# Cross-attention and ternary FFN: query norms to ScalarE, one plane copy to VectorE, clamped ternary weights

## The edit

1. The query norm goes from one VectorE operation over 128x512 to four ScalarE copies of 128x128 with a per-partition scale, placed ahead of the exponentials. The key norm stays with VectorE.
2. The copy of the turned upper plane (`home_p_hi`) goes to VectorE for head 0 of a pair; head 1 stays with ScalarE, and is copied one trip sooner in its loop.
3. A plane of `P16` is now 256 contiguous columns for each query tile, where it was two pieces of 128 columns. `PTh` and `PTl` take that order, and the attention matmul reads its moving operand in two pieces.
4. Ternary weights: in place of two compares (`wpos`, `wneg`), a subtraction and a multiplication, VectorE makes the limits plus and minus the scale, clamps each group between them, and compares the weight with its clamped value; GpSimd multiplies the mask by the clamped value.
5. The order of work within a trip of the loop changes on VectorE, ScalarE and GpSimd, ternary chunks run in other trips, and the layer norms and residual turns of some batches too.

```diff
@@ -91,9 +91,10 @@
...
                for u in range(2)]
         gsum = sb("gsum", [P, CG])
+        lim = sb("lim", [P, 2 * CG])
         gsr = [sb(f"gsr{i}", [P, CG], bf16) for i in range(2)]
-        wpos = [sb(f"wpos{i}", [P, CG, GROUP], bf16) for i in range(2)]
-        wneg = [sb(f"wneg{i}", [P, CG, GROUP], bf16) for i in range(2)]
+        big = [sb(f"big{i}", [P, CG, GROUP], bf16) for i in range(2)]
+        clamped = [sb(f"clamped{i}", [P, CG, GROUP], bf16) for i in range(2)]
         wt = Wor[:, 0:H // 2, :].rearrange(flat3).bitcast(bf16).rearrange("p (n k) -> p n k", k=GROUP)
         w1b = wt[:, 0:NG // 2, :].rearrange(flat3).rearrange("p (j d) -> p j d", j=HT)
@@ -120,18 +121,15 @@
...
         Pr = [sb(f"Pr{u}", [P, QT, SKV]) for u in range(2)]
         P16 = [sb(f"P16{u}", [P, 2 * KT * QT * P], fp16) for u in range(2)]
-        PTh = [sb(f"PTh{u}", [P, KT, SQ], f32r) for u in range(2)]
-        PTl = [sb(f"PTl{u}", [P, KT, SQ], f32r) for u in range(2)]
+        PTh = [sb(f"PTh{u}", [P, QT * KT, P], f32r) for u in range(2)]
+        PTl = [sb(f"PTl{u}", [P, QT * KT, P], f32r) for u in range(2)]
         Oh = [sb(f"Oh{u}", [P, SQ], f32r) for u in range(2)]
         Ol = [sb(f"Ol{u}", [P, SQ], f32r) for u in range(2)]
...
 
         def plane(u, part, t):
-            v = P16[u][:, :].rearrange("p (h k t c) -> p h k t c", h=2, k=KT, t=QT)
-            return v[:, part, :, t, :]
-
-        def tile_p(u, t):
-            return Pr[u][:, t, :].rearrange("p (k c) -> p k c", k=KT)
+            n = (part * QT + t) * SKV
+            return P16[u][:, n:n + SKV]
 
         def kept(place, n):
@@ -301,10 +300,10 @@
...
 
         X_CALLS = [(0, bT[0])] + [(b % B, bT[1]) for b in range(1, 2 * B - 1)] + [(B - 1, bO)]
-        X_AT = {4: 2, 8: 3, 16: 4, 24: 5, 28: 6, 30: 7}
-
-
-        LN_AT = {2: (1, 2), 5: (2, 3), 6: (3, 4), 10: (0, 5), 18: (1, 6), 26: (2, 7)}
+        X_AT = {4: 2, 8: 3, 16: 4, 26: 5, 28: 6, 30: 7}
+
+
+        LN_AT = {2: (1, 2), 5: (2, 3), 9: (3, 4), 10: (0, 5), 18: (1, 6), 26: (2, 7)}
 
         CTX_AT = {6: 1, 11: 2, 19: 3}
@@ -329,7 +328,7 @@
...
 
 
-        T_AT = {i: c for c, i in enumerate([4, 5, 6, 7, 10, 11, 12, 13, 14, 15, 18, 19, 20, 21, 22, 23])}
+        T_AT = {i: c for c, i in enumerate([5, 6, 7, 10, 11, 12, 13, 14, 15, 18, 19, 20, 21, 22, 23, 24])}
 
         block = es.enter_context(nc.Block())
@@ -402,7 +401,7 @@
...
                 if i == 17:
                     turn_w(0)
-                if i == 25:
+                if i == 26:
                     turn_w(1)
             for n in range(T4 // 2):
@@ -453,7 +452,7 @@
...
                     gp.wait_ge(pt_land[u], 16 * n)
                 for t in range(QT):
-                    last = gp.tensor_scalar(plane(u, 0, t), tile_p(u, t), rs[u][:, t:t + 1], UNIT,
+                    last = gp.tensor_scalar(plane(u, 0, t), Pr[u][:, t, :], rs[u][:, t:t + 1], UNIT,
                                             ALU.mult, ALU.mult)
                 last.then_inc(hi_done[u], 1)
@@ -492,10 +491,8 @@
...
                 if c == 0:
                     gp.wait_ge(ww_done, PAIRS)
-                gp.tensor_tensor(wpos[p][:, :, :], wpos[p][:, :, :], wneg[p][:, :, :], ALU.subtract).then_inc(t_dif, 1)
-                gp.wait_ge(t_dif, c + 1)
-                gp.tensor_tensor(wt[:, CG * c:CG * (c + 1), :], wpos[p][:, :, :],
-                                 gsr[p][:, :].unsqueeze(2).broadcast_to([P, CG, GROUP]), ALU.mult).then_inc(t_done, 1)
+                gp.tensor_tensor(wt[:, CG * c:CG * (c + 1), :], big[p][:, :, :], clamped[p][:, :, :],
+                                 ALU.mult).then_inc(t_done, 1)
 
             def key_norms(n):
@@ -542,11 +539,12 @@
...
                 if pair(i + 1):
                     split_p_hi(i + 1, 0)
+                if pair(i):
+                    home_p_lo(i, 1)
+                if pair(i + 1):
                     split_p_hi(i + 1, 1)
                 if i + 4 < PAIRS:
                     split_q_hi(i + 4)
-                if pair(i):
-                    home_p_lo(i, 1)
                 if i in LN_AT:
                     ln_rstd(LN_AT[i][1], LN_AT[i][0])
@@ -630,6 +628,13 @@
...
                                           bias=nb[u][:, t:t + 1], scale=1.0, accum_out=su[u][:, t:t + 1])
                 last.then_inc(exp_done[u], 1)
+
+            def q_norm(n):
+                act.wait_ge(r_done, n + 1)
+                act.wait_ge(qt_done, n)
+                for j in range(UT):
+                    last = act.activation(qn[:, j, :], bA[:, j * D:(j + 1) * D], ACT.Copy, scale=rr[:, j:j + 1])
+                last.then_inc(qn_done, 1)
 
             def home_p_hi(n, u):
@@ -708,17 +713,17 @@
...
                 if pair(i + 2):
                     square_k(i + 2)
-                if pair(i - 1):
-                    home_p_hi(i - 1, 1)
                 if i in X_AT:
                     x_hi(X_AT[i])
                 if i + 2 in T_AT:
                     ternary(T_AT[i + 2])
+                if pair(i + 2):
+                    q_norm(i + 2)
                 exps(i + 1, 0)
                 if pair(i - 1):
                     o_hi(i - 1, 1)
-                exps(i + 1, 1)
                 if i == -1:
+                    exps(0, 1)
                     ww_hi(0)
                     ww_hi(1)
@@ -727,12 +732,13 @@
...
                 if i == -1:
                     ww_hi(2)
+                else:
+                    exps(i + 1, 1)
                 if i == 0:
                     ww_hi(5)
+                    ww_hi(6)
                 if pair(i):
-                    home_p_hi(i, 0)
-                if i == 0:
-                    ww_hi(6)
+                    home_p_hi(i, 1)
                 if pair(i + 2):
                     k_hi(i + 2)
@@ -743,12 +749,10 @@
...
                 if i + 1 in CTX_AT:
                     ctx_copy(CTX_AT[i + 1])
-            home_p_hi(STEPS - 2, 1)
             relu(0)
             hidden(0)
             relu(1)
             o_hi(STEPS - 2, 1)
-            home_p_hi(STEPS - 1, 0)
             hidden(1)
             home_p_hi(STEPS - 1, 1)
@@ -864,8 +868,10 @@
...
                     pe.wait_ge(wwl_done, PAIRS - 1)
                 for k in range(KT):
-                    last = three(bO[:, u * SQ:(u + 1) * SQ], ch[:, KT * b + k, :], cl[:, KT * b + k, :],
-                                 PTh[u][:, k, :], PTl[u][:, k, :], k == 0, k == KT - 1)
+                    tiles = slice(k, QT * KT, KT)
+                    dst = bO[:, u * SQ:(u + 1) * SQ].rearrange("p (t q) -> p t q", t=QT)
+                    last = three(dst, ch[:, KT * b + k, :], cl[:, KT * b + k, :],
+                                 PTh[u][:, tiles, :], PTl[u][:, tiles, :], k == 0, k == KT - 1)
                 last.then_inc(av_done[u], 1)
 
@@ -1095,8 +1101,6 @@
...
             def q_norm(n):
                 dve.wait_ge(r_done, n + 1)
-                if n >= 1:
-                    dve.wait_ge(qt_done, n)
                 dve.tensor_tensor(qn[:, :, :], bA[:, :].rearrange("p (t d) -> p t d", t=UT),
                                   rr[:, 0:UT].unsqueeze(2).broadcast_to([P, UT, D]), ALU.mult).then_inc(qn_done, 1)
@@ -1106,6 +1110,13 @@
...
                 dve.tensor_tensor(kn[:, :, :], bB[:, :].rearrange("p (t d) -> p t d", t=UT),
                                   rr[:, UT:2 * UT].unsqueeze(2).broadcast_to([P, UT, D]), ALU.mult).then_inc(kn_done, 1)
+
+            def home_p_hi(n, u):
+                dve.wait_ge(pt_land[u], 16 * (n + 1))
+                if n >= 1:
+                    dve.wait_ge(av_done[u], n)
+                dve.tensor_copy(PTh[u][:, :, :].rearrange(flat3),
+                                T16[u][:, 0:KT * QT, :].rearrange(flat3)).then_inc(pth_done[u], 1)
 
             def q_lo(n):
@@ -1136,7 +1147,7 @@
...
                 dve.wait_ge(hi_done[u], n + 1)
                 for t in range(QT):
-                    last = dve.scalar_tensor_tensor(plane(u, 1, t), tile_p(u, t), rs4[u][:, t:t + 1], plane(u, 0, t),
+                    last = dve.scalar_tensor_tensor(plane(u, 1, t), Pr[u][:, t, :], rs4[u][:, t:t + 1], plane(u, 0, t),
                                                     ALU.mult, ALU.subtract)
                 last.then_inc(lo_done[u], 1)
@@ -1163,10 +1174,16 @@
...
             def t_compare(c):
                 w2x = slot(c)
-                scale = gsr[c % 2][:, :].unsqueeze(2).broadcast_to([P, CG, GROUP])
                 dve.wait_ge(t_scr, c + 1)
-                dve.tensor_tensor(wpos[c % 2][:, :, :], w2x, scale, ALU.is_gt)
-                dve.scalar_tensor_tensor(wneg[c % 2][:, :, :], w2x, -1.0, scale, ALU.mult, ALU.is_gt).then_inc(t_pn, 1)
+                dve.tensor_scalar(lim[:, 0:CG], gsr[c % 2][:, :], 1.0, None, ALU.mult)
+                dve.tensor_scalar(lim[:, CG:2 * CG], gsr[c % 2][:, :], -1.0, None, ALU.mult).then_inc(t_lim, 1)
+                dve.wait_ge(t_lim, c + 1)
+                for g in range(CG):
```

(36 more changed lines are left out.)

## What the kernel has to compute

```python
# x (4, 256, 256); ctx (4, 256, 128); 16 heads of D = 128
def attention(hidden, ctx):
    q = (hidden @ Wq).reshape(B, Sq, H, D)
    k = (ctx @ Wk).reshape(B, Skv, H, D)
    v = (ctx @ Wv).reshape(B, Skv, H, D)
    q, k = rmsnorm(q, gq), rmsnorm(k, gk)
    attn = softmax(einsum("bqhd,bkhd->bhqk", q, k) / sqrt(D), axis=-1)
    return einsum("bhqk,bkhd->bqhd", attn, v).reshape(B, Sq, H * D) @ Wo

def ternary_weight(w, group=64):          # one scale for each 64 weights
    wg = w.astype(bfloat16).reshape(-1, group)
    scale = clip(mean(abs(wg), axis=-1, keepdims=True), 1e-8, None)
    return (clip(round(wg / scale), -1, 1) * scale).reshape(w.shape)

def ffn(x):                               # hidden size 1024
    h = square(relu(x @ ternary_weight(W_fc).T))
    return rms_norm(h) @ ternary_weight(W_proj).T

x = x + attention(layernorm(x), ctx)
out = x + ffn(layernorm(x))
```

## Where the time went without the edit

| what | value |
|---|---|
| time, median of 3 | 346.46 us (345.93 to 346.47) |
| profiled execution, its own time | 344.7 us |
| its span | 342.9 us |
| TensorE busy | 300.7 us (88%) |
| VectorE busy | 302.9 us (88%) |
| ScalarE busy | 262.1 us (76%) |
| GpSimd busy | 258.8 us (75%) |
| mean granted TensorE clock | 0.989 of full speed |

### Its profile

One profiled execution on the slowest core, in us unless ns is written; L12 is line 12 of the kernel. 1 busy time (PEld: TensorE's weight loads), 2 busy tenths in 40 slices (PEclk: granted clock), 3 DMA queues, 4 the chain that ended last, 5 costly groups with the idle time before them and its releaser, 6 DMA issues.

```text
span 342.9 us, 7984 instructions
## 1 busy us (share of the span) xinstructions
PE 300.7 (88%) x2309; PEld 283.4 (83%) x2309; DVE 302.9 (88%) x714; ACT 262.1 (76%) x1052; POOL 258.8 (75%) x415
## 2 busy tenths in 40 slices
PE   7878879788989889799998898999988998879995
PEld 6866879788878889788898897888988997768894
DVE  3569997999999899999998999999999999756975
ACT  3867767777867889788888797888877886575862
POOL 4576687767998878888889788888987988453672
PEclk9999998999999999999999999999999998999999
DMA  6964382273333533333333635333338333510003
GB/s 190 361 217 107 57 237 66 61 185 62 62 63 62 64 62 63 62 64 62 65 63 61 125 62 63 62 63 62 64 62 124 63 62 66 91 31 2 1 0 124
DMA packets 82283, 29.36 MB, mean 86 GB/s; under 512 B 72512, under 2 KB 81728, under 8 KB 82240
## 3 DMA queue, kind: packets, MB, share of 16 engines
q1 hardware_dynamic: 81952, 28.85, 39.3%
q10 hardware_dynamic: 288, 0.00, 0.0%
HBM read 9.96 MB, written 1.05 MB: 32 GB/s over the span
## 4 chain that ended last, share of the span: by engine, by line
DVE 41%; issue 18%; PE 14%; ACT 10%; POOL 9%; DMA 7%; SPq 0%; POOLq 0%; ACTq 0%; DVEq 0%
DVE P L1139 11%; DVE nb L1122 5%; DMA Wvr<-P 4%; DVE kl L1116 3%; ACT Pr L630 3%; DVE wneg L1169 2%; DMA Wqr<-in_L_xattn_Wq 2%; DVE kn L1107 2%; DVE Ol L1084 2%; DVE qn L1100 2%; PE bS L1008 2%; ACT kh L623 2%; POOL P L456 2%; DVE xn L1079 1%; DVE wpos L1168 1%
## 5 line engine op out<-in xcount | busy, mean ns | idle before, releaser
L630 ACT ACTIVATE Pr<-bS,nb 128x256 f32<-128x256 f32 x128 | 59.6, 471 | 39.3 <-DVE nb L1122 39.1
L456 POOL TENSOR_SCALAR P<-Pr,rs 128x256 f16<-128x256 f32 x128 | 64.3, 502 | 24.9 <-DVE rs L1129 15.9
L1139 DVE SCALAR_TENSOR_TENSOR P<-Pr,rs,P 128x256 f16<-128x256 f32 x128 | 66.9, 562 | 0.0
L464 POOL TENSOR_SCALAR PTl<-Wvr 128x512 fp32r<-128x512 f16 x64 | 41.8, 653 | 17.8 <-DMA Wvr<-P 14.1
L1122 DVE TENSOR_REDUCE nb<-bS 128x2 f32<-128x512 f32 x64 | 43.4, 679 | 1.8 <-PE bS L775 1.8
L773 PE MATMUL bO<-PTh,ch 128*128 128x256 f32 x128 | 37.9, 296 | 5.9 <-DVE Ol L1084 3.5
L773 PE MATMUL bY<-WWh,Oh 128*128 128x256 f32 x128 | 37.8, 295 | 5.0 <-DVE xt L1174 3.6
L638 ACT ACTIVATE PTh<-Wvr 128x512 fp32r<-128x512 f16 x64 | 42.1, 658 | 0.0
L826 PE MATMUL bT<-ident,qn 128*128 128x128 f32 x128 | 20.8, 285 | 19.6 <-DVE qn L1100 19.5
L773 PE MATMUL bS<-kh,qh 128*128 128x256 f32 x128 | 36.8, 287 | 0.1
L514 POOL TENSOR_TENSOR rr<-sse,mhalf 128x4 f32<-128x4 f32 x32 | 34.7, 1083 | 2.7
(11 more groups left out here) (185 smaller groups left out, 1169.9 us busy)
## 6 DMA issues: line engine op xcount, KB each, us to landing
Wqr<-in_L_xattn_Wq SPq DMA_DIRECT2D x8, 256.0 KB, 5.7
Wor<-in_L_xattn_Wo SPq DMA_DIRECT2D x2, 1024.0 KB, 10.1
Wkr<-in_L_xattn_Wk SPq DMA_DIRECT2D x8, 128.0 KB, 3.2
Wvr<-in_L_xattn_Wv SPq DMA_DIRECT2D x2, 512.0 KB, 7.1
Wvr<-P SPq DMA_TRANSPOSE x64, 3.2
WvT<-in_L_ffn_W_fc SPq DMA_DIRECT2D x1, 1024.0 KB, 6.0
Wor<-in_L_ffn_W_proj SPq DMA_DIRECT2D x1, 1024.0 KB, 5.6
out<-xn SPq DMA_DIRECT2D x4, 256.0 KB, 2.2
```

The source lines that it names most:

```text
L456: last = gp.tensor_scalar(plane(u, 0, t), tile_p(u, t), rs[u][:, t:t + 1], UNIT, ALU.mult, ALU.mult)
L464: gp.tensor_scalar(PTl[u][:, :, :].rearrange(flat3), T16[u][:, KT * QT:2 * KT * QT, :].rearrange(flat3), 1.0, 1.0, ALU.mult, ALU.mult).the ...
L630: last = act.activation(Pr[u][:, t, :], bS[u][:, t * SKV:(t + 1) * SKV], ACT.Exp, bias=nb[u][:, t:t + 1], scale=1.0, accum_out=su[u][:, t: ...
L1139: last = dve.scalar_tensor_tensor(plane(u, 1, t), tile_p(u, t), rs4[u][:, t:t + 1], plane(u, 0, t), ALU.mult, ALU.subtract)
```

## Measured

Change in run time: +2.4%.

The kernel after took 354.38 us, median of four runs (352.99 to 355.4), beside 346.19 us (344.79 to 346.47) for the kernel before on the same chip. The ratio is 1.0242, with a 95% interval of 1.0196 to 1.0288, so about 8.2 us were added. In the experiments the kernel before took 344.3 to 344.9 us; there the ratio puts the kernel after, which was not timed again, at about 353 us (1.0242 x 344.3 = 352.6).

The account below looks back on a forecast made before the run. VectorE was taken to set the pace; its work removed and added summed to about -4 us (between +1 and -13), with ScalarE's extra work fitting its idle time. Predicted 342.5 us, range 336 to 351.

Parts of the forecast that it names:

- the sum over VectorE: VectorE's stream, work removed and added by the change: near -4 us in all, between +1 and -13.
- VectorE sets the pace: Middle of the kernel, 200 to 240 us: VectorE busy 39.05 of 40 us, more than any other engine.
- 21.0 us out, 13.3 us in, 7.7 less: VectorE: 31 query norms leave (21.0 us), 32 upper-plane copies come (13.3 us), 7.7 us less in all.
- The ternary work adds about 4 us: VectorE's ternary operations: 1.7 us against 1.15, up to 9 us more over 16 chunks, about 4 expected because tiny operations overlap.
- Contiguous planes, nothing to 5 us: VectorE's 128 lower-plane subtractions: contiguous planes may make them shorter, by nothing to 5 us.
- ScalarE can take it: ScalarE: loses a 0.663 us copy, gains 1.14 us of scaled copies; half a microsecond more per pair fits its idle 6.5 us.
- The lower part leaves earlier, which shortens the way to its transpose: Lower part of head 0: leaves before the second rescale, which should shorten the way to its transpose; no size given.
- The strongest way to the other side: VectorE's plane copy and clamps cost more beside GpSimd, ScalarE's later exponentials hold it up 0.2 us per pair: about 352 us.

Follow-up runs that it names:

- the kernel with the wide clamps: Kernel after with GpSimd's old order, the six limit and clamp operations replaced by a minimum and a maximum over 128x256: 346.64 us, ratio 1.0051.

## Looking back

### Why the prediction was wrong

The forecast was 342.5 us against 346.5 before, faster; measured were 354.4 us against 346.2, 2.4% slower. The step that failed is the sum over VectorE. By it VectorE was to lose about 4 us of work; it gained 11.3 (302.9 to 314.2 us busy), and as its stream sets the pace of the changed loop, the kernel grew by 8.2.

The main cause is what the change put on VectorE. The clamped ternary form took 13.2 us more than the two compares, where 4 were forecast, and alone in the kernel before it cost 13 us (357.5 us beside 344.3). The 128 subtractions that make the lower planes took 6.8 us more, where nothing to 5 us less was forecast. Together with 14.4 us for the copy of the upper plane, this outweighed the 21.0 us of query norm that left.

The term that the sum had at nothing is what VectorE loses beside GpSimd. A subtraction that meets a GpSimd copy or upper-plane product ends 0.27 us after it, and takes 0.87 or 0.69 us in place of 0.47. In the changed order of GpSimd, the copy of the second lower plane stands between its two upper-plane products, and VectorE's first pair of subtractions meets the copy and the product behind it in nearly every trip: 1.49 us for the pair. Three measurements show where this loss is paid in time:

- With the place of this one GpSimd call put back and all else changed, the kernel took 344.3 us beside 344.3 for the kernel before: the whole slowdown is gone. In a ternary trip 0.43 us of the gain is in the clamps, which no longer met GpSimd's ternary product, and 0.18 in the subtractions.
- With that copy cut to half its columns, from 0.62 to 0.41 us, the pair fell to 1.27 us and the kernel to 348.3, though the chain of waits in these trips has no GpSimd operation in it.
- With the same new place of the call in the kernel before, the subtractions took 6.4 us less (66.9 to 60.5) and the time stayed (344.6). So the loss counts only where VectorE sets the pace.

The collision is not new, though. In the kernel before, the first subtraction already met the copy (0.86 us), and the second compare met another copy (0.83 us in place of 0.41). What the change added is mostly length of its own: where GpSimd hardly held them, the two compares took 13.3 us for all 16 chunks (in the changed kernel with the compares put back) and the clamped form 25.5 (in the changed kernel with the GpSimd call put back). Putting the call back worked because it removed more collision than the change had brought.

Step by step:

- **"VectorE sets the pace."** Right for the changed kernel: a trip with ternary work is 9.06 us of VectorE's stream, against 8.30 before. For the kernel before it was half of the truth. Moving the query norm alone took 12.9 us of busy time off VectorE and the kernel only went from 344.3 to 343.7 us, with ScalarE busy 37 to 38 of 40 us and a chain through the transposes, GpSimd, ScalarE and VectorE that is as long. I had compared busy shares and not asked what the second longest loop was.
- **"21.0 us out, 13.3 us in, 7.7 less."** The sizes were near: 21.0 out and 14.4 in. The subtraction of one from the other is what failed. The copy alone on VectorE made the kernel 8.3 us slower, the norm alone off it 0.6 faster (within the noise), both together 5.6 slower (350.5 us). Added work on the fullest engine cost 70% of its length or more; removed work counted only down to the next loop.
- **"The ternary work adds about 4 us."** Mis-sized: VectorE's ternary operations went from 18.4 to 31.6 us, 13.2 more. The prediction's own prices, 0.2 us for each of six small operations and 0.476 for the compare, gave 1.7 us a chunk and up to 9 us more; that was near the case without collision, 1.59 us a chunk. It then went down to 4 because tiny operations overlap, and that discount did not come. Four clamps of 64 columns took 0.93 us start to end (0.23 each) with only GpSimd's power operation beside them, where one operation over all 256 columns takes 0.41, and 1.36 us where they meet GpSimd's ternary product. The Trainium skill, in VectorE: DVE Perf Modes, section "The TRN2 errata — SBUF-src ops pay a fixed extra latency per instruction", says that many small tiles pay a fixed cost each that one large tile pays once; the 0.93 against 0.41 us agree. Putting the old ternary form back in the changed kernel brought only 4 us (348.9), and VectorE then waited 13.1 us in all for GpSimd's product before it could write the next scale.
- **"Contiguous planes, nothing to 5 us."** Nothing: alone they gave a ratio of 0.9993. In the changed kernel the subtractions rose from 66.9 to 73.7 us in all, by the collision with the upper-plane product: 0.22 us for a pair, in some 30 trips.
- **"ScalarE can take it."** Four norm copies took 1.14 us in a trip, as estimated, and in the changed kernel ScalarE had room: undoing both moves there made it 14 us slower (366.9). In the kernel before's order, with both copies still on it, little room was left.
- **"The lower part leaves earlier, which shortens the way to its transpose."** This step had no price. In the changed order the earlier place put the subtractions beside GpSimd's copy and the product behind it. Whether the way to the transpose became shorter was not tested.
- **The strongest way to the other side** named copies and clamps that cost more while GpSimd runs, and 352 us. That was near the event in its number and in half of its mechanism; ScalarE's later exponentials, the other half, are not in the chain of the regular trips. It had been given too little weight, though the trace before shows the same compare at 0.75 us in the chain in one trip and at 0.34 in another.

The Trainium skill states a rule for this in SBUF — State Buffer, section "Who interferes with whom": VectorE and GpSimd share a second pair of ports as an exclusive lock; a VectorE operation with two SBUF inputs contends with a GpSimd operation that reads SBUF, one in a two-port mode contends with GpSimd, and one with at most one SBUF input outside such a mode does not. The traces agree in most cases: subtractions, compares and clamps that start beside a copy, an upper-plane product or the ternary product wait for its end, while the maxima (0.68 us), both norms (0.68) and the key part (0.74), which read PSUM, keep their time in every overlap that was looked at. They do not agree for GpSimd's power over four columns: it reads SBUF for 1.05 to 1.27 us, and subtractions beside it keep their 0.47. And the rule alone does not forecast the loss, as the kernel before has such collisions too; what decides is how many more of them a new order makes, and on which stream.

Four things stay open. The costs do not add up: in the kernel before, the clamps alone cost 13.2 us, the two moves 5.6, and planes and GpSimd's order nothing, some 19 us where 8.2 were measured. The new order on VectorE and ScalarE should have given the rest back, but it was never run alone. With GpSimd's call put back the pairs of subtractions still take 1.11 and 1.06 us instead of 0.87; the trace shows one subtraction of each pair beside a GpSimd operation (0.71 beside the product, 0.67 beside the end of the copy), and no run separates it. The chain that held the kernel at 8.30 us per trip once the norm had left was read from the trace too. And why a subtraction that was held ends 0.27 us after the other operation, no run shows.

### What to carry to other kernels

Before adding up an engine's stream, list what VectorE and GpSimd do at the same moment, and price it: here a subtraction that met a GpSimd copy or product of a plane ended only 0.27 us after it, and a clamp that met GpSimd's ternary product took 0.74 us in place of 0.30. Where VectorE set the pace, moving one call of an engine with slack was worth 8 us, and cutting a copy by 0.2 us gave 5 us back; where it did not, 6.4 us less in the subtractions gave nothing. Expect work put on the fullest engine to cost 70% of its length or more, and work taken off it to count only down to the next loop; try each half of a swap alone. Don't discount small operations below what their rows say. When an engine has been relieved and the time doesn't move, read its waits for a guard that is stricter than the data needs: moving one wait from the scales to the masks turned 346.6 us into 338.9, which beat both kernels by 1.6% or more.

### What the runs showed that was not expected

- A subtraction that waits for a GpSimd copy or product ends 0.27 us after it, whether the copy is whole, halved, or already under way: 0.87 us beside the whole copy, 0.66 beside the half, 0.67 where the copy had started 0.22 us before. GpSimd's power over four columns, 1.1 us long, held nobody up.
- It matters which of the two starts first: the compare of weight and clamped value kept its 0.29 us where it started 0.07 us before a GpSimd copy, which then took 0.71 us in place of 0.62, and took 0.58 us where it started 0.19 us behind one.
- With GpSimd's call put back, the kernel with the wide clamps had the least work on VectorE and was the slowest: 296.8 us busy in 346.6, against 303.0 in 344.3 with the four clamps and 301.3 in 344.8 with the old compares. What they waited for decided, not how much VectorE had to do.
- A late producer in an in-order queue outweighs all of this: the key norm and its factors, moved behind the ternary work and, on GpSimd, behind a copy that waits for a DMA, cost 24 us (368.4 against 344.8).
